# Early ids for the first gathers, fewer pauses between gathers, and one signal per one-hot block, in a recommendation tower

**Trace summary.** The page is one execution under the profiler, slowest core; times in us unless marked ns, Lnnn a source line. Parts: engine busy times, 40 slices in busy tenths (PEclk is TensorE's granted clock), DMA queues, the critical chain, the costliest instruction groups (busy, mean ns, idle before and its releaser), DMA issues.

```text
span 335.3 us, 5846 instructions
## 1 busy us (share of the span) xinstructions
PE 327.8 (98%) x1606; PEld 114.0 (34%) x1606; DVE 262.1 (78%) x247; ACT 221.0 (66%) x1595; POOL 203.7 (61%) x343
## 2 busy tenths in 40 slices
PE   7999999999998999999999999999999999999997
PEld 7333332433332333333333333333333333322332
DVE  3954968687787889888698789899998998989130
ACT  1010300400799999999959897997695879999432
POOL 2788888888888756565474524788885345483000
PEclk9999999999999999999999999999999999999999
DMA  7951132321323242614050300312111000000000
GB/s 202 400 205 23 20 89 84 89 85 24 87 57 87 55 144 67 280 49 141 12 178 17 106 14 12 106 17 86 58 41 34 2 31 1 0 3 0 0 3 0
DMA packets 12755, 24.36 MB, mean 73 GB/s; under 512 B 4002, under 2 KB 4002, under 8 KB 12595
## 3 DMA queue, kind: packets, MB, share of 16 engines
q1 hardware_dynamic: 7954, 19.70, 17.4%
q0 software_dynamic: 4096, 4.20, 6.4%
q10 hardware_dynamic: 672, 0.09, 0.2%
HBM read 23.98 MB, written 0.00 MB: 72 GB/s over the span
## 4 chain that ended last, share of the span: by engine, by line
PE 90%; DMA 4%; POOL 2%; issue 1%; DVE 1%; ACT 0%; ACTq 0%; DVEq 0%
PE y_ps L732 33%; PE y_ps L721 21%; PE z_ps L756 17%; PE t_ps L699 5%; PE y_ps L773 3%; DMA kept<-in_tbl,ids_sb 3%; PE t_ps L680 2%; POOL kept L504 2%; PE y_ps L808 2%; PE t_ps L661 2%; PE z_ps L661 2%; DMA ids_sb<-in_ids 2%; PE y_ps L738 2%; PE t_ps L814 1%; PE t_ps L688 0%
## 5 line engine op out<-in xcount | busy, mean ns | idle before, releaser
L548 ACT ACTIVATE row_prod<-row_prod 128x64 f32<-128x64 f32 x768 | 183.6, 241 | 20.0 <-DVE row_prod L615 19.9
L629 DVE TENSOR_TENSOR prod<-y_ps,x 128x1024 f32<-128x1024 f32 x118 | 140.6, 1216 | 31.1 <-PE y_ps L732 30.8
L548 ACT ACTIVATION_READ_ACCUMULATOR row_prod<-row_prod 128x1 f32 x768 | 143.7, 187 | 0.0
L732 PE MATMUL y_ps<-x,w_sb 64*128 64x512 f32 x472 | 122.0, 616 | 0.9 <-DVE prod L629 0.4
L615 DVE TENSOR_TENSOR row_prod<-y_ps,kept 128x1024 f32<-128x1024 f32 x72 | 87.0, 1217 | 13.9 <-PE y_ps L721 13.8
L504 POOL DMA_INDIRECT rows<-in_tbl,ids_sb x64 | 60.8, 951 | 50.4 <-PE y_ps L732 23.8
L721 PE MATMUL y_ps<-w_rows_sb,x 64*128 64x512 f32 x288 | 77.1, 618 | 0.2
L504 POOL DMA_INDIRECT kept<-in_tbl,ids_sb x64 | 63.4, 990 | 22.7 <-POOL spacer L499 13.6
L471 POOL TENSOR_TENSOR row_prod<-row_prod 128x512 f32<-128x512 f32 (+4 forms) x80 | 48.5, 606 | 29.4 <-DVE row_prod L615 24.2
L732 PEld LDWEIGHTS y_ps<-x,w_sb 64*128 64x128 f32 x472 | 40.2, 186 | 69.2 <-issue 34.9
L756 PE MATMUL z_ps<-prod,selector 128*32 128x512 f32 x492 | 59.6, 599 | 0.0
(11 more groups left out here) (48 smaller groups left out, 112.7 us busy)
## 6 DMA issues: line engine op xcount, KB each, us to landing
w_sb<-in_w_units SPq DMA_DIRECT2D x16, 512.0 KB, 3.5
w_rows_sb<-in_w_rows SPq DMA_DIRECT2D x18, 256.0 KB, 2.8
x<-in_ids_one_hot SPq DMA_DIRECT2D x8, 256.0 KB, 6.3
table<-in_small_tables SPq DMA_DIRECT2D x8, 256.0 KB, 6.4
w_sb<-in_w SPq DMA_DIRECT2D x1, 1792.0 KB, 7.7
kept<-in_tbl,ids_sb POOLq DMA_INDIRECT x64, 2.6
rows<-in_tbl,ids_sb POOLq DMA_INDIRECT x64, 2.5
w_sb<-in_w SPq DMA_DIRECT2D x1, 512.0 KB
```

Of the source, the lines that this page charges most:

```text
L548: ins = act.activation(own, own, ACT.Copy, accum_out=z_rows[:, bt, column:column + 1])
L629: dve.tensor_tensor(prod[:, at:at + 2, :], y_ps[:, s % Y_SLOTS], leaf, ALU.mult).then_inc(prod_ready, 1)
L732: ins = pe.matmul(y_ps[:, slot, h, :], w_sb[own, c % W_SLOTS, at:at + P], x[own, m, :], start=True, stop=True)
```

**Starting point.**

| what | value |
|---|---|
| median of 3 runs | 337.1 us (335.44 to 338.61) |
| profiled execution, its own time | 337.42 us |
| profiled execution, span | 335.3 us |
| TensorE (PE) busy | 327.8 us, 98% |
| VectorE (DVE) busy | 262.1 us, 78% |
| ScalarE (ACT) busy | 221.0 us, 66% |
| GpSimd (POOL) busy | 203.7 us, 61% |
| chain that ended last | PE 90%, DMA 4%, POOL 2% |

**Computes.**

```python
# 512 samples, 40 fields, D = 64; tables of 1000 to 125000 rows
e = stack([tbl_f[ids[:, f]] for f in range(40)], axis=1)       # (512, 40, 64)
viW = einsum('bpd,pde->bpe', e[:, i_idx], W)                   # 780 pairs i < j, W (780, 64, 64)
z = einsum('bpe,bpe->bp', viW, e[:, j_idx])                    # (512, 780)
h = concatenate([z, dense_ctx], axis=1)                        # (512, 796)
h = maximum(h @ W_top1 + b_top1, 0)                            # (512, 512)
h = maximum(h @ W_top2 + b_top2, 0)                            # (512, 256)
y = h @ W_top3                                                 # (512, 1)
```

**Modification.** The ids are laid out by the host in the order of the gathers, with a partition's ids side by side. ScalarE's queue loads those of the first two gathered pairs first, with a signal of their own, then the row numbers, then the rest. GpSimd's small memset and wait between gathers (the spacer) now begin behind the first 24 gathers, not behind the first 8. One-hot blocks are signalled to TensorE, and given back, one by one instead of two by two. There are 14 warm-up products instead of 17.

```diff
-WARM_UP = 17
-TK_STEP = 2
-TK_STEPS = TK // TK_STEP
-ROWS_AT = {0: [(n, i) for n in range(2) for i in range(TK_STEPS)] + [(2, 0), (2, 1), (2, 2)], 1: [(2, 3)],
-           3: [(3, 0)], 5: [(3, 1)], 6: [(3, 2)], 8: [(3, 3)]}
+WARM_UP = 14
+ROWS_AT = {0: [(n, k) for n in range(2) for k in range(TK)] + [(2, k) for k in range(6)], 1: [(2, 6), (2, 7)],
+           3: [(3, 0), (3, 1)], 5: [(3, 2), (3, 3)], 6: [(3, 4), (3, 5)], 8: [(3, 6), (3, 7)]}
-CLOSE_GATHERS = 8
+CLOSE_GATHERS = 24
+FIRST_IDS = 2 * 2
...
-        ids_sb = sb("ids_sb", [P, BT, F], I32)
+        ids_sb = sb("ids_sb", [P, 2 * len(GATHERED), BT], I32)
...
-            pool.wait_ge(ids_loaded, 16)
+            pool.wait_ge(first_ids_loaded, 16)
             for n, k in enumerate(GATHERED):
                 place, use = rows_of(n)
+                if 2 * n == FIRST_IDS:
+                    pool.wait_ge(ids_loaded, 16)
...
-                        bass.IndirectOffsetOnAxis(ap=ids_sb[:, bt, f:f + 1], axis=0),
+                        bass.IndirectOffsetOnAxis(ap=ids_sb[:, 2 * n + h, bt:bt + 1], axis=0),
...
+            act.dma_start(ids_sb[:, 0:FIRST_IDS, :], ids[:, 0:FIRST_IDS, :]).then_inc(first_ids_loaded, 16)
             act.dma_start(numbers[:], row_numbers).then_inc(numbers_loaded, 16)
-            act.dma_start(ids_sb[:], ids.rearrange("(t p) f -> p t f", p=P)).then_inc(ids_loaded, 16)
+            act.dma_start(ids_sb[:, FIRST_IDS:, :], ids[:, FIRST_IDS:, :]).then_inc(ids_loaded, 16)
...
-                for k in range(TK_STEP * step, TK_STEP * step + TK_STEP):
-                    ins = dve.tensor_scalar(one_hot[:, :, k, :], ids_all[:, 2 * n:2 * n + 2, :],
-                                            numbers[:, k:k + 1], None, ALU.is_equal)
-                ins.then_inc(one_hot_made, 1)
+                dve.tensor_scalar(one_hot[:, :, k, :], ids_all[:, 2 * n:2 * n + 2, :],
+                                  numbers[:, k:k + 1], None, ALU.is_equal).then_inc(one_hot_made, 1)
...
-                    if k % TK_STEP == 0:
-                        pe.wait_ge(one_hot_made, TK_STEPS * n + k // TK_STEP + 1)
+                    pe.wait_ge(one_hot_made, TK * n + k + 1)
```

More of the change, by code:

```diff
@@ L334, in dlrm_tower @@
         out_ps = t_ps[0:1, :]
+        first_ids_loaded = sem("first_ids_loaded")
         ids_loaded = sem("ids_loaded")
@@ L581, in _, with make_rows @@
                 dve.memset(selector[D * n:D * n + D, 30 + n:31 + n], 1.0).then_inc(selector_ready, 1)
-            def make_rows(n, step):
-                if n == 0 and step == 0:
+            def make_rows(n, k):
+                if n == 0 and k == 0:
                     dve.wait_ge(numbers_loaded, 16)
-                if step == 0:
+                if k == 0:
                     dve.wait_ge(looked_loaded[n], 32)
-                if n > 0 and step < TK_STEPS - 1:
-                    dve.wait_ge(one_hot_used, (TK_STEPS - 1) * (n - 1) + step + 1)
+                if n > 0 and k < TK - 1:
+                    dve.wait_ge(one_hot_used, (TK - 1) * (n - 1) + k + 1)
                 elif n > 0:
                     dve.wait_ge(turned, TURN_SEQ["look", LOOKS[n - 1]] + 1)
-                for k in range(TK_STEP * step, TK_STEP * step + TK_STEP):
-                    ins = dve.tensor_scalar(one_hot[:, :, k, :], ids_all[:, 2 * n:2 * n + 2, :],
-                                            numbers[:, k:k + 1], None, ALU.is_equal)
-                ins.then_inc(one_hot_made, 1)
+                dve.tensor_scalar(one_hot[:, :, k, :], ids_all[:, 2 * n:2 * n + 2, :],
+                                  numbers[:, k:k + 1], None, ALU.is_equal).then_inc(one_hot_made, 1)
             def add_partial(job):
@@ L639, in _ @@
             for s in range(STEPS):
-                for n, step in ROWS_AT.get(s, ()):
-                    make_rows(n, step)
+                for n, k in ROWS_AT.get(s, ()):
+                    make_rows(n, k)
                 for job in JOBS_AT[s]:
@@ L664, in look_up @@
                         ins.then_inc(turned, 1)
-                    elif k % TK_STEP == TK_STEP - 1:
+                    else:
                         ins.then_inc(one_hot_used, 1)
@@ L873 @@
     arrays = {
-        "in_ids": a["ids"],
+        "in_ids": np.ascontiguousarray(a["ids"][:, [ORDER[2 * k + h] for k in GATHERED for h in range(2)]]
+                                       .reshape(BT, P, -1).transpose(1, 2, 0)),
         "in_ids_one_hot": np.ascontiguousarray(a["ids"][:, ONE_HOT_FIELDS].T),
```

**After the run.** Change in run time: -0.59%.

The changed kernel takes 335.04 us (median of 32 runs, 334.6 to 337.01), the kernel before in the same comparison 337.16 us (median of 32, 335.06 to 339.34). The ratio is 0.9941, 95% interval 0.9924 to 0.9957: about 2.0 us faster. The profiled execution took 334.97 us, its span is 332.7 us against 335.3. The times of the kernel before lie in three groups, near 335.4, 337 and 338.6 us, and the profile before is one of the middle group; those of the changed kernel lie in two, 26 of the 32 near 335 us and six near 336.7.

A forecast was written before the change was run, and what follows sets the result against it. TensorE was taken to bound the kernel, busy 327.8 of 335.3 us, so only its idle stretches could be won: 0.8 + 1.6 + 0.2 = 2.6 us, perhaps 3. Expected 334.4 us, range 332.4 to 336.4.

The forecast's parts named there:

- TensorE's waits for two gathers: TensorE's idle stretches before the first gathered pair's turn, 0.80 us, and at the last kept pair, 1.64 us; both won.
- this lead: At the last kept gather: issued some 7 us earlier, after the 24th moves from 43.40 to about 36 us.
- the wait at the first turned pair: TensorE before turning the first gathered pair: the eighth gather lands near 21 us, before the second look-up ends; 0.8 us won.
- the main wait: TensorE at the last kept pair, waiting for its last gather: the earlier gather removes this wait, 1.64 us.
- an earlier first table: Before the first look-up: the table's load may come a little sooner, behind fewer small packets; 0.2 us won.
- the landing of the row numbers: At GpSimd's start: 128 small packets took 4.3 us, so the first gather can begin at about 5.3 instead of 6.85 us.
- the shorter warm-up and the single signals win nothing: At TensorE's start: the look-up already waits for the table; one-by-one signals matter little, as TensorE never waited for one-hot rows.
- The feared collision: At the first tables' loads: denser gathers take DMA time, table 3.5 us late, about 338 us; slower by over 1%: 0.05.

**Why the prediction was right, and where it was not.**

It was right in sign, mechanism and range: 334.4 us was forecast, within 332.4 to 336.4, and 335.04 was measured (ratio 0.9941, interval 0.9924 to 0.9957).

**Main cause.** The forecast said that the change wins TensorE's waits for two gathers. TensorE bounds the kernel (busy 98% of the span) and stood still for 1.64 us, about 103 us in, for the last gather of the last kept pair. The change issues that gather at 97.09 us instead of 101.15, and the wait is zero. With the early ids alone the kernel took 335.0 us, with fewer pauses alone 335.19, with neither of them, but with the shorter warm-up and the single signals, 336.79, against 336.86 of the kernel before. In the traces of the first two this wait is gone; in that of the third it is 1.58 us. So the gain is the gathers' lead, however it is come by. One thing stays open. In all four traces that have this wait, a 512 KB load of weights was issued within 0.16 us of the gather. In the first trace the gather then took 3.38 us to land, where it took 2.3 us with fewer pauses alone and no load beside it. So up to 1.1 of the 1.64 us may come from this meeting rather than from the gather's late issue; no run separates the two.

**The two parts do not add.** Either alone gives nearly the whole, since each covers the wait by itself: the early ids issue the last kept gather 2.07 us earlier (99.08 us instead of 101.15), and fewer pauses 3.48 us (97.67). The prediction gave this lead as some 7 us, carried over from the 24th gather; it is 7.85 us at the 24th gather but 4.06 us at the last kept one, mostly because GpSimd then waits for the step counts. The error costs nothing, as lead past the need has no price: with the whole change and no pause in the first 64 gathers the kernel took 334.81 us.

**The step that was mis-sized.** The sum was 0.8 us for the wait at the first turned pair, 1.6 us for the main wait and 0.2 us for an earlier first table, 2.6 us in all. It took the 0.8 us as if every execution had it. Three traces of the kernel before have 0.80, 0.78 and none. Their mean, 0.53 us, with 1.64 us for the main wait is 2.2 us, close to the measured 2.0. In the one profiled pair the spans differ by the forecast 2.6 us (335.3 to 332.7), because that execution of the kernel before had both waits in full. The mechanism holds: the first gather starts at 5.21 us, where 5.3 was forecast from the landing of the row numbers.

**Luck in the size.** That the measured 2.0 us comes so near the sum is in part luck. Eight of 34 executions of the kernel before lie near 335.4 us at a clock of 1.00, only some 0.4 us above the changed kernel, and 19 near 336.8. So the gain is nearly 2 us in the common execution and small in about a quarter of them. That quarter may lack the 1.6 us wait; this is not shown. And 11 of the 32 times behind the median of the kernel before lie in its slowest group, against six of 32 of the changed kernel. At the 1.7 us that a dip of TensorE's clock costs there, this makes an estimated 0.3 of the 2.0 us, and no run shows that the change has to do with it.

**The start.** That the shorter warm-up and the single signals win nothing was right: on their own they gave a ratio of 0.9997 (0.9976 to 1.0018). The first look-up waits for its table, and fewer warm-up products only turn warm-up into waiting (1.21 us of it after the change). The look-up began at 7.73 us instead of 7.91, as the forecast 0.2 us had it. Three traces of the kernel before have 7.84 to 7.91, the whole change with no pause in 64 gathers 7.60, the early ids alone 7.82, and the shorter warm-up with the single signals 8.05. So 0.1 to 0.3 us may be the change's, and no run shows which part of it would bring it.

**The feared collision did not come.** The dearest way to lose was that earlier gathers delay the first tables. Two gathers were issued before the first look-up, and its table landed no later. The Trainium skill (DMA: Bandwidth & Descriptors, "SWDGE vs HWDGE vs iDMA") says that GpSimd's and SyncE's transfers sit in different queues of each DMA engine, which takes turns between them. What the trace shows where both are under way fits this, though not the turns themselves: gathers issued at 14 to 17 us in the kernel before, while the DMA engines moved 408 GB/s, take 5.2 to 6.1 us to land, a quiet one 2.5 us.

**What to carry to other kernels.**

An engine that issues a long train of transfers at an even spacing carries a delay of its start on to the last one, as long as nothing else paces it: look for the wait of the bounding engine far down the train, and shift the train by whatever is cheapest at its head. Once the wait is covered, more lead is worth nothing, so parts that each cover it must not be added up. Before a small wait enters a sum at its full length, see whether it stands in more than one trace.

**What was not expected of the hardware.**

TensorE's granted clock can dip in the last layers of this single-core kernel. In one execution of the kernel before the mean fell from 1.00 (2.4 GHz) to 0.89 in 320 to 325 us and 0.77 in 325 to 330 us, that is, to the lower level of 1.2 GHz for part of each stretch, and cost 1.7 us; in another it stayed at 1.00. The work before the dip was the same in these two traces: 16 matmuls from 315 to 320 us, where the stretch from 305 to 310 us had 30. The Trainium skill (TensorE: Matmul & The Clock Gate, "What's actually happening") says that the throttled clock is the default and that activity lifts it; a dip where fewer matmuls run would fit that, but the rows count TensorE as busy throughout. Seven of 34 executions of the kernel before and six of 32 of the changed one have a mean clock of 0.995 over the span, as the execution with the dip has; where in the span theirs fell, and why only some have it, is not shown here.

A gather's landing took longer with a load issued beside it: the last kept gather took 3.38 us when a 512 KB load of weights was issued within 0.01 us of it (101.15 and 101.14 us), 3.5 us in another execution of the kernel before with the load 0.03 us ahead, and 2.3 us with fewer pauses alone, at 97.67 us with no such load:

```profile
101.14 0.33 SPq L406 DMA_DIRECT2D w_sb<-in_w_units  x1
```
